# Three gathers instead of four ahead of GpSimd's wait, in a CIN tower on eight cores

### What does this kernel compute?

```python
e = jnp.stack([tbl_0[ids[:, 0]], tbl_1[ids[:, 1]], ..., tbl_38[ids[:, 38]]], axis=1)
# _cin_forward(e, [w0, w1, w2], [b0, b1, b2])
prev, logit = x, []
for k in range(3):
    h = prev.shape[1]                                  # 39, 128, 128
    z = jnp.einsum('bmd,bhd->bdmh', x, prev).reshape(b, D, m * h)
    t = jnp.einsum('bdc,co->bdo', z, ws[k]) + bs[k]    # 128 units
    t = jnp.transpose(t, (0, 2, 1))
    t = t / jnp.sqrt(jnp.sum(t * t, axis=(-2, -1), keepdims=True))
    logit.append(t); prev = t
z = jnp.sum(jnp.concatenate(logit, axis=1), axis=-1)   # 384 per sample
h = jnp.concatenate([z, dense_ctx], axis=1)
h = jnp.maximum(h @ W_top1 + b_top1, 0.0)
h = jnp.maximum(h @ W_top2 + b_top2, 0.0)
y = h @ W_top3
```

### Which lines change?

Chunk 2 now holds three gathered fields instead of four, so three gathers are issued ahead of GpSimd's wait and sixteen behind it. The fourth gathered field becomes a chunk of its own (chunk 6), behind the chunks of the lookups; it moves in the order of the fields accordingly. The number of product rows goes from 838 to 835. By chunk, the rows were 16, 32, 48, 64, 80, 96, 145, 132, 108, 117 and are 16, 32, 33, 60, 76, 92, 24, 145, 132, 108, 117. The blocks had 96, 120, 120, 126, 126, 124, 128 rows and have 80, 126, 126, 126, 126, 124, 128; `NEEDS` goes from 3, 5, 6, 7, 8, 9, 10 to 3, 5, 7, 8, 9, 10, 11 chunks. The queue of SyncE asks for the weights of layer 0 from the third block on (two loads of 320 KB) only when the three gathers have landed.

```diff
-ORDER = LOOKED_UP[:8] + GATHERED[:4] + LOOKED_UP[8:] + GATHERED[4:]
+ORDER = LOOKED_UP[:8] + GATHERED[:3] + LOOKED_UP[8:] + GATHERED[3:]
-SIZE = [4, 4, 4, 4, 4, 4, 5, 4, 3, 3]
+SIZE = [4, 4, 3, 4, 4, 4, 1, 5, 4, 3, 3]
-STARTS = [0, 96, 216, 336, 462, 588, 710]
-ENDS = [*STARTS[1:6], 712, len(PAIRS)]
+STARTS = [0, 80, 206, 332, 458, 584, 707]
+ENDS = [*STARTS[1:6], 708, len(PAIRS)]
@@ sync
                 sp.dma_start(dst[:, 0:FOLD1 * O], src[:, 0:FOLD1 * O]).then_inc(w0_first, 16)
+            sp.wait_ge(gathered[0], 16 * SIZE[FAR[0]])
             for dst, src in ((W0A, a["w0a"]), (W0B, a["w0b"])):
                 sp.dma_start(dst[:, FOLD1 * O:], src[:, FOLD1 * O:]).then_inc(w0_in, 16)
@@ vector, pick_sum
-                f = t if t < 8 else t + 4
+                f = t if t < 8 else t + SIZE[2]
@@ vector
             products(5)
+            products(6)
             dve.wait_ge(w0_in, 32)
             fold_w0(FOLD1, NBLK)
-            products(6)
+            products(7)
@@
-            products(7)
             products(8)
+            products(9)
             dve.wait_ge(w0h_ready, 1)
             nc.vector.tensor_tensor(W0L, W0_SPLIT, tile_of(PHf[:, 0], NT - 1)[:, 0:(NBLK - SPLIT) * O],
                                     ALU.subtract).then_inc(w0l_ready, 1)
-            products(9)
+            products(10)
```

### What did one profiled run look like?

How to read it: one execution, slowest core, us unless ns; L and a number is a source line. 1 busy time by engine, 2 the same in 40 slices (tenths; PEclk the granted TensorE clock), 3 DMA queues, 4 the chain that set the end, 5 groups by cost and what they waited for, 6 DMA issues and landing times. The chain is left out here.

```text
span 286.8 us, 5067 instructions; the slowest of 8 cores (283.6 to 286.8 us)
## 1 busy us (share of the span) xinstructions
PE 278.0 (97%) x1322; PEld 224.9 (78%) x1322; DVE 252.0 (88%) x807; ACT 228.3 (80%) x783; POOL 230.1 (80%) x214
## 2 busy tenths in 40 slices
PE   8598999999999999999999999999999999999996
PEld 8564668788788888878888888878888888888885
DVE  5698468896998999999999889999988898889882
ACT  3527845898996989898888888888998888888822
POOL 4688800389979899999999999889899999999920
PEclk9999999999999999999999999999999999999999
DMA  6946016500000000000400000000000000000000
GB/s 143 256 138 183 3 32 209 140 0 2 0 2 1 2 0 1 1 2 8 181 2 2 0 0 5 1 0 0 3 1 0 0 3 1 0 0 2 2 0 0
DMA packets 4562, 9.53 MB, mean 33 GB/s; under 512 B 1251, under 2 KB 2341, under 8 KB 4534
## 3 DMA queue, kind: packets, MB, share of 16 engines
q1 hardware_dynamic: 3782, 8.98, 11.0%
q0 software_dynamic: 608, 0.16, 0.6%
q10 hardware_dynamic: 144, 0.08, 0.1%
HBM read 9.22 MB, written 0.00 MB: 32 GB/s over the span
## 5 line engine op out<-in xcount | busy, mean ns | idle before, releaser
L321 POOL TENSOR_TENSOR ARENA<-ARENA 128x512 f32<-128x512 f32 x188 | 199.8, 1092 | 16.9 <-ACT ARENA L473 12.1
L473 ACT ACTIVATE ARENA<-bank,emb 128x128 f32<-128x128 f32 x636 | 179.6, 383 | 20.5 <-PE bank L910 17.8
L717 DVE SCALAR_TENSOR_TENSOR ARENA<-bank,emb,ARENA 128x128 f32<-128x128 f32 x518 | 149.6, 346 | 3.7 <-PE bank L910 1.6
L908 PE MATMUL bank<-WH,PH 128*128 128x512 f32 x320 | 125.8, 393 | 0.5 <-DVE ARENA L717 0.5
L910 PE MATMUL bank<-WH,PL 128*128 128x512 f32 x320 | 123.5, 386 | 0.0
L909 PE MATMUL bank<-WL,PH 128*128 128x512 f32 x320 | 122.8, 384 | 0.0
L908 PEld LDWEIGHTS bank<-WH,PH 128*128 128x128 f32 x320 | 60.1, 188 | 14.2 <-DVE ARENA L717 1.7
L910 PEld LDWEIGHTS bank<-WH,PL 128*128 128x128 f32 x320 | 60.0, 188 | 12.3
L909 PEld LDWEIGHTS bank<-WL,PH 128*128 128x128 f32 x320 | 60.2, 188 | 11.0
L304 POOL DMA_INDIRECT emb<-in_tbl,idx x19 | 26.4, 1387 | 9.2 <-issue 4.6
L717 DVE SCALAR_TENSOR_TENSOR ARENA<-bank,emb,ZERO 128x128 f32<-128x128 f32 x64 | 19.5, 348 | 8.9 <-PE bank L910 8.8
(11 more groups left out here) (104 smaller groups left out, 172.4 us busy)
## 6 DMA issues: line engine op xcount, KB each, us to landing
ARENA<-in_w SPq DMA_DIRECT2D x8, 624.0 KB, 4.6
ARENA<-in_near SPq DMA_DIRECT2D x4, 256.0 KB
ARENA<-in_wt SPq DMA_DIRECT2D x1, 768.0 KB
ARENA<-in_wt SPq DMA_DIRECT2D x1, 512.0 KB
ARENA<-in_near SPq DMA_DIRECT2D x1, 320.0 KB
ARENA<-in_w0a SPq DMA_DIRECT2D x1, 320.0 KB
ARENA<-in_w0b SPq DMA_DIRECT2D x1, 320.0 KB
emb<-in_tbl,idx POOLq DMA_INDIRECT x19
```

Of the source, the lines that this page charges most:

```text
L321: return nc.gpsimd.tensor_tensor(dst, one, two, ALU.add)
L473: ins = nc.scalar.activation(V[:, v % NV, O * i:O * i + O], U[place(g) % NRING][:, O * i:O * i + O], ACT.Copy, scale=X[:, m, u % D:u % D + 1])
L717: nc.vector.scalar_tensor_tensor(dst, U[place(g) % NRING][:, O * i:O * i + O], X[:, m, u % D:u % D + 1], ZERO[:] if fresh else accD[:, u % ...
L908: nc.tensor.matmul(dst, PH[:, k, d, :], WH[:, k, cols], start=True, stop=False)
```

### What were the times without the change?

| what | before |
|---|---|
| time, median of 3 runs (lowest to highest) | 289.35 us (288.15 to 289.58) |
| the profiled execution: its time, and its span | 288.93 us, 286.8 us |
| spans of the 8 cores | 283.6 to 286.8 us |
| TensorE busy (matmuls) | 278.0 us, 97% |
| VectorE busy | 252.0 us, 88% |
| ScalarE busy | 228.3 us, 80% |
| GpSimd busy | 230.1 us, 80% |
| GpSimd's indirect DMAs, 19 | 26.4 us, mean 1.387 us |

### What happened to the run time?

The edit cost 1.8% of the run time.

After the change the kernel takes 293.95 us (median of 4 runs, 293.83 to 294.08). The kernel before, beside it, takes 289.04 us (4 runs, 288.15 to 289.58). The ratio is 1.0177 (1.0148 to 1.0205): 4.9 us slower, and outside the range forecast.

The account below looks back on a forecast made before the run. The prediction took TensorE to bound the kernel up to 52.4 us; of block 1's 0.45 us, VectorE's tail left some 0.3, so 0.2 to 0.3 us off 289.35 gave 289.1 us, 8 times in 10 between 287.8 and 290.1.

Parts of the forecast that it names:

- the range forecast: Whole kernel: 289.1 us predicted, 8 times in 10 between 287.8 and 290.1 us; within 0.5% given 0.75.
- TensorE decides up to layer 1: Before layer 1, at 52.4 us: TensorE hardly waits from 23.21 us on, so only an earlier layer 0 there saves time.
- its idle of 1.12 us at 23.21 us: TensorE in layer 0: this idle is no wait for products and was left as it stands.
- Block 0 starts 0.29 us earlier: TensorE's turn at 14.40 us: chunk 2 makes 15 rows fewer at 0.0195 us a row, so it starts 0.29 us earlier.
- Block 1 starts 0.45 us earlier: TensorE's next turn: chunks 3 and 4 lose four rows each, so block 1 may start about 0.45 us earlier.
- block 2 needs only an early gather more: Block 2 needs the one-field chunk, whose gather is first behind the hold, at 9.79 us, long before it is wanted.
- the 0.2 to 0.3 us of the forecast: Whole kernel: the predicted net saving off 289.35 us, with all from 52.4 us on as before.
- The later gathers bring the last products 1.21 us later: One more gather behind GpSimd's hold delays the next by 1.21 us, and the last products by as much.
- VectorE's tail leaves room for 0.3 us: VectorE's last splits: idle of 1.35 us takes up 1.21, but the last split holds TensorE, leaving some 0.3 of 0.45 us.
- The later request of weights costs nothing: Layer 0's other weights, asked for later: no visible cost, as the fold needing them comes more than 10 us after.
- The strongest way to the other side, slower gathers and 291.0 us: VectorE slows sixteen held gathers: last lands 3 us later, splits end 1.7 later, 291.0 us; slower by over 0.5% given 0.11.

### Why was the prediction wrong?

**The main cause.** In the kernel after, three of the four cores of one die get TensorE's completion signals late, by up to 8 us, between about 12 and 25 us, and TensorE stands still behind them, as ScalarE's copies and then TensorE's own matmuls wait for them. On core 3, the slowest, the four tiles of block 0 were all turned by the time that TensorE began its next work at 15.11 us; ScalarE's copies of them began at 14.38, 15.88, 18.81 and 22.48 us, where the undisturbed core 5 needed 2.03 us for all four from 12.94 on. TensorE waited, was busy for 4.17 of the 7.00 us from 12 us on (core 5: 6.56), was granted half its clock for 10.24 us, and started layer 1 at 57.31 us instead of 49.40. The slowest core of the kernel before started it here:

```profile
52.41 0.39 PE L908 MATMUL bank<-WH,PH 128*128 128x512 f32 x1
```

The 4.90 us between 52.41 and 57.31 are the 4.91 that were measured between the medians.

That the signals and not the transposes are late is read from the records of semaphore updates: on core 3 the signal of the fourth tile came 8.33 us after its matmul began (14.13 to 22.46), on core 5 after 0.28 us. The Trainium skill ("Perfetto Trace Analysis", section "Tensor Engine Instruction (MATMUL, LD_WEIGHTS)") says that the end shown for a matmul is estimated, and that the semaphore goes out only once PSUM has acknowledged the writes. The trace agrees in that the turn's modelled end, 14.41 us, says nothing of the signal at 22.46.

The gathers have a part in it: with all gathers but the first three held until block 0 was copied, its four copies ran in one go on all eight cores, although the loads moved 260 GB/s in that stretch (250 in the kernel after). That run was no faster (295.11 us), as the held gathers then made VectorE wait, so the trace shows the cure and the time does not. Holding back layer 1's weights (294.42 us, and on another chip a slowest core of 294.4 on the disturbed die), taking SyncE's new wait out (294.6), or turning block 0 later (294.86) left the copies as late. The same relation is seen earlier in the kernel: with three gathers ahead of the wait VectorE used the first lookup on the disturbed die at 7.74 to 8.06 us, with four put back ahead at 8.82 to 9.35.

One other possible cause stays open. The die with the late signals is in every run also the die on which the trace loses records of semaphore updates (between 12 and 24 us it keeps 44 on core 3 and 249 on core 5; with the gathers held 149 and 183), so the recording of these very executions may have a part in the delay.

**Which part of the change.** The new order, chunks and blocks alone, with four gathers ahead and no wait of SyncE, are enough: they made the slowest core of the disturbed die 294.0 us against 289.8, and it started layer 1 at 55.85 us (52.41 in the kernel before, on another chip). Four gathers ahead with everything else changed took 292.65 against 288.89, so the place of the fourth gather brings some 1.2 us by the medians, which their intervals do not make certain. SyncE's wait alone in the kernel before cost 0.25% (-0.15% to 0.65%). So it is the chunks and blocks in the main, some 3 to 4 us. They are not needed for late signals, though: the kernel before, with only its fourth gather moved behind GpSimd's wait, started layer 1 at 56.16 to 61.90 us on the disturbed die and at 53.08 to 54.93 on the other. Why the kernel before, which met late signals too, lost less by them stays open: turning block 0 as late as before didn't cure it, so the earlier start alone is not the answer.

**Step by step.**

- *TensorE decides up to layer 1, and flows on as before once block 0 is turned; its idle of 1.12 us at 23.21 us "is no wait for products, and I let it stand".* This is the step that failed. That idle was a late signal already, and what the prediction let stand as it was grew to the 4.9 us. ScalarE of the kernel before, on the core that was read, copying blocks 0 and 1:

```profile
15.09 1.55 ACT L416 COPY ARENA<-bank 96x512 f32<-96x512 f32 x3 [1.39 <-PE bank L785]
18.07 0.58 ACT L416 COPY ARENA<-bank 96x512 f32<-96x512 f32 x1 [1.44 <-remote]
22.57 0.58 ACT L416 COPY ARENA<-bank 120x512 f32<-120x512 f32 x1 [3.91 <-PE bank L785]
```

  The gap of 1.44 us inside one block, and a copy 2.5 us after the turn of block 1 began at 20.07, belong to no work: the undisturbed core 4 of the same execution copied block 0 in one row of 2.04 us, and layer 1 began there at 49.26 us. The wait was taken for a constant, and was a wait that the change multiplied.
- *Only the slowest core was read.* Beside it stood a die whose cores were up to 3.2 us ahead at the start of layer 1 (49.24 against 52.41); comparing them would have shown where the kernel before loses time.
- *Block 0 starts 0.29 us earlier.* It started 1.94 us earlier (14.40 to 12.46, slowest core to slowest core). The products of chunks 1 and 2 gave 0.25 (1.56 to 1.31 us), as forecast; the other 1.69 came from the first lookup (9.47 to 7.78), whose signal was less late behind three gathers. On the undisturbed die core 5, whose VectorE before had waited 1.28 us for the fourth gather, started layer 1 at 49.40 instead of 51.00. That is another mechanism than the fewer rows of the forecast, and worth nothing, as the slowest core sets the time.
- *Block 1 starts 0.45 us earlier, and block 2 needs only an early gather more.* Block 1 did, by 0.40 us on the undisturbed core 4 (18.06 to 17.66). But block 2 now needs the products of the single-field chunk too, 24 rows, and these take VectorE as long as the rows saved ahead of them: its products for block 2 end at 21.40 us and the block is turned at the same time in both kernels. Core 4, before and after:

```profile
21.45 0.70 PE L785 MATMUL bank<-eye,ARENA 128*120 128x128 f32 x4 [0.52 <-DVE ARENA L570]
21.45 0.70 PE L787 MATMUL bank<-eye,ARENA 128*126 128x128 f32 x4 [0.89 <-DVE ARENA L571]
```

  Layer 1 starts at 49.26 us in both. So the 0.2 to 0.3 us of the forecast are not there even where no signal is late.
- *The later gathers bring the last products 1.21 us later, and VectorE's tail leaves room for 0.3 us.* On the slowest core they cost nothing: the first gather behind the wait was issued at 8.53 us instead of 9.79, because the lookups came earlier, and the last products ended at 36.82 instead of 39.45. On the undisturbed core 4 the last products started 0.94 us later (34.55 to 35.49), and layer 1 no later. The 0.3 does not follow from the prediction's own figures: an idle of 1.35 us less 1.21 leaves 0.14.
- *The later request of weights costs nothing.* It held: the kernel before with this wait alone took 1.0025 (0.9985 to 1.0065) of its time.
- *The strongest way to the other side, slower gathers and 291.0 us.* The side was right and the road was not: the last products were not later on the slowest core, TensorE's signals were.

The fall of the clock is a consequence. In the stretch from 19 to 26 us it was 0.50 on core 3, 1.00 on core 5, and 1.00 again on core 3 once the gathers were held. The Trainium skill ("TensorE: Matmul & The Clock Gate", section "What's actually happening") says that the engine's default is the throttled clock, and that activity lifts it; the trace agrees, as in this stretch of the kernel after half clock came on cores 0, 1 and 3 alone, whose copies of block 0 were 1.4 to 3.7 us apart. Its size can be read from the turn of block 1, 3.62 us at half clock and 2.05 at full.

### What carries over to other kernels?

Compare a fast core with the slowest one in the same execution before an idle of the slowest core is called a constant: work that is equal and takes 3 us less on another core is a wait, and a change may stretch it. Where an engine idles with "issue" or "remote" as its releaser and its producer had gone on to later work, look at the semaphore's own record, not at the producer's end, and count how many of these records the trace has kept. Where a tight handshake of two engines is set beside many small indirect transfers, time it on all cores with the transfers held, and count what the held transfers cost later.

### What did the runs show of the hardware?

- TensorE's signal to ScalarE came 0.28 us after its matmul began on one die and up to 8.33 us after it on the other, in one execution and for the same instruction. TensorE answered ScalarE's copies on the die with late signals 0.06 to 0.15 us after their end. Which die it was changed with the chip.
- Without gathers issued from 8.5 us on, the signals of block 0 were not late, but gathers alone are not sufficient: with all but three gathers held, GpSimd issued the rest from 15.75 to 41.8 us, and the copies of block 1, from 19.05 us on, came without such gaps. What delays the signals, why on one die, and why not there, was not shown.
- On the die with late signals the trace kept 2311 to 2570 records of semaphore updates a core, on the other 2728 to 2746.
- In the kernel before with only its fourth gather moved behind GpSimd's wait, this gather, issued at 8.76 us, could be used only at 14.79 us.
